# The reciprocal square root of a layer norm in nine VectorE steps in place of eleven

**Profile.** How to read it: one execution, slowest core, us unless ns; L and a number is a source line. 1 busy time by engine, 2 the same in 40 slices (tenths; PEclk the granted TensorE clock), 3 DMA queues, 4 the chain that set the end, 5 groups by cost and what they waited for, 6 DMA issues and landing times.

```text
span 2035.3 us, 27981 instructions
## 1 busy us (share of the span) xinstructions
PE 1903.8 (94%) x9880; PEld 1538.7 (76%) x9880; DVE 1213.9 (60%) x2890; ACT 951.3 (47%) x1916; POOL 437.5 (21%) x438
## 2 busy tenths in 40 slices
PE   6789999999989999999999999999899999999996
PEld 5566777677766777777777767778898988989875
DVE  4556665574664574575475566564566666666576
ACT  4344444343443443444354344333566666666553
POOL 2301001001001001100100100120455555555322
PEclk9889999999999999999999999999999999999998
DMA  7976246336245328326436434555688989988597
GB/s 280 370 259 215 66 146 225 122 115 228 90 160 200 112 93 271 133 83 220 145 125 207 138 103 156 167 223 165 182 251 252 256 252 260 255 252 250 136 274 184
DMA packets 137705, 387.67 MB, mean 190 GB/s; under 512 B 16848, under 2 KB 16992, under 8 KB 130656
## 3 DMA queue, kind: packets, MB, share of 16 engines
q0 software_dynamic: 49584, 203.33, 33.4%
q1 hardware_dynamic: 87552, 182.49, 27.4%
q10 hardware_dynamic: 432, 0.07, 0.0%
HBM read 281.08 MB, written 104.74 MB: 190 GB/s over the span
## 4 chain that ended last, share of the span: by engine, by line
PE 73%; DVE 11%; DMA 8%; ACT 4%; issue 3%; POOL 1%; SPq 1%; DVEq 0%; ACTq 0%; POOLq 0%
PE banks L749 20%; PE banks L751 19%; PE banks L750 19%; DMA moe_dn_raw<-w_dn,w_index 5%; PE banks L816 4%; PE banks L830 2%; PE banks L836 2%; PE banks L823 1%; DMA xT_lo<-xt_scratch 1%; DVE pair_stats L1143 1%; PE banks L782 1%; PE banks L937 1%; DVE probsT L1300 1%; PE banks L943 1%; PE banks L812 1%
## 5 line engine op out<-in xcount | busy, mean ns | idle before, releaser
L749 PE MATMUL banks<-xT_hi,ffn_gate_up_hi 128*128 128x512 f32 x704 | 298.9, 425 | 8.3 <-DMA xT_lo<-xt_scratch 6.4
L751 PE MATMUL banks<-xT_hi,ffn_gate_up_lo 128*128 128x512 f32 x704 | 277.7, 394 | 0.0
L750 PE MATMUL banks<-xT_lo,ffn_gate_up_hi 128*128 128x512 f32 x704 | 277.3, 394 | 0.0
L749 PE MATMUL banks<-moe_gu_hi,moe_xT_hi 128*128 128x352 f32 x568 | 197.1, 347 | 5.7 <-DVE moe_xT_lo L1455 5.7
L1015 ACT COPY q_one_head<-qT 32x128 f32<-32x128 f32 x512 | 151.1, 295 | 94.5 <-PE banks L816 89.2
L1448 DVE TENSOR_TENSOR moe_gu_lo<-moe_gu_raw,moe_gu_hi 128x704 fp32r<-128x704 f32 x156 | 135.8, 887 | 87.5 <-ACT moe_gu_hi L1072 81.6
L751 PE MATMUL banks<-moe_gu_hi,moe_xT_lo 128*128 128x352 f32 x568 | 183.8, 324 | 0.0
L750 PE MATMUL banks<-moe_gu_lo,moe_xT_hi 128*128 128x352 f32 x568 | 183.0, 322 | 0.0
L749 PEld LDWEIGHTS banks<-xT_hi,ffn_gate_up_hi 128*128 128x128 f32 x704 | 133.9, 190 | 52.3 <-issue 12.7
L750 PEld LDWEIGHTS banks<-xT_lo,ffn_gate_up_hi 128*128 128x128 f32 x704 | 134.1, 190 | 33.9 <-issue 9.1
L751 PEld LDWEIGHTS banks<-xT_hi,ffn_gate_up_lo 128*128 128x128 f32 x704 | 133.7, 190 | 29.1
(11 more groups left out here) (298 smaller groups left out, 4373.3 us busy)
## 6 DMA issues: line engine op xcount, KB each, us to landing
ffn_w_raw<-w_ffn SPq DMA_DIRECT2D x176, 384.0 KB
att_w_hi<-att_w_split SPq DMA_DIRECT2D x112, 256.0 KB, 3.7
att_w_lo<-att_w_split SPq DMA_DIRECT2D x112, 256.0 KB, 4.3
x_normed_by_expert<-x_normed POOLq DMA_DIRECT2D x26, 771.0 KB, 16.4
x_in<-x SPq DMA_DIRECT2D x32, 256.0 KB, 4.4
x<-x SPq DMA_DIRECT2D x32, 256.0 KB, 5.3
out<-x POOLq DMA_DIRECT2D x32, 256.0 KB, 2.6
fin_ffn_out<-ffn_out SPq DMA_DIRECT2D x32, 256.0 KB, 7.5
```

Source lines behind the costliest of these rows:

```text
L749: pe.matmul(out_ap, l_hi, r_hi, start=start, stop=False)
L750: pe.matmul(out_ap, l_hi, r_lo, start=False, stop=False)
L751: return pe.matmul(out_ap, l_lo, r_hi, start=False, stop=stop)
```

**Starting point.**

| what | before |
|---|---|
| median of 3 runs | 2029.71 us (2024.03 to 2031.78) |
| profiled execution: time, span | 2037.38 us, 2035.3 us |
| mean granted TensorE clock | 0.982 |
| TensorE busy | 1903.8 us (94%) |
| VectorE busy | 1213.9 us (60%), 2890 instructions |
| ScalarE busy | 951.3 us (47%) |
| GpSimd busy | 437.5 us (21%) |

**Reference program.**

```python
def _layernorm(x, axis=-1, eps=1e-05):
    m = jnp.mean(x, axis=axis, keepdims=True)
    v = jnp.var(x, axis=axis, keepdims=True)
    return (x - m) / jnp.sqrt(v + eps)

...
    x = x + _layernorm(_L0_attn_ref(_layernorm(x, axis=-1), ...), axis=-1)
    x = x + _layernorm(_L0_ffn_ref(_layernorm(x, axis=-1), ...), axis=-1)
    return x
```

**Change tried.** The starting guess and the first Newton step get fitted constants, and the second and third Newton steps become one step of third order: from t = y * y * (64/9) * var, y becomes y * (t * (t - 10/3) + 5), up to scale. With more than one column that is 2 + 3 + 2 + 2 = 9 steps in place of 2 + 3 * 3 = 11. The table of scale factors has three columns in place of four, so the first step writes 3n columns in place of 4n.

```diff
-RSQRT_GUESS = float(0x5F3759DF)
+RSQRT_GUESS = float(0x5F1FFFF9)
+RSQRT_FIRST = (2.38924456, 0.703952253)
+RSQRT_SCALE = (8 / 3 / RSQRT_FIRST[1]) ** 2
...
-            chain(ve, ve.scalar_tensor_tensor(out=vs, in0=var.unsqueeze(1).to_broadcast([P, 4, n]), scalar=EPS,
-                                              in1=newton[:, :].unsqueeze(2).to_broadcast([P, 4, n]), op0=ALU.add,
+            chain(ve, ve.scalar_tensor_tensor(out=vs, in0=var.unsqueeze(1).to_broadcast([P, 3, n]), scalar=EPS,
+                                              in1=newton[:, :].unsqueeze(2).to_broadcast([P, 3, n]), op0=ALU.add,
                                               op1=ALU.mult))
...
-            for i in range(3):
+            def y_squared_var(i):
                 if n == 1:
-                    chain(ve, ve.scalar_tensor_tensor(out=t, in0=y_, scalar=vs[:, i + 1, 0:1], in1=y_,
-                                                      op0=ALU.mult, op1=ALU.mult))
+                    chain(ve, ve.scalar_tensor_tensor(out=t, in0=y_, scalar=vs[:, i, 0:1], in1=y_, op0=ALU.mult, op1=ALU.mult))
                 else:
                     chain(ve, ve.tensor_tensor(t, y_, y_, ALU.mult))
-                    chain(ve, ve.tensor_tensor(t, t, vs[:, i + 1, :], ALU.mult))
-                chain(ve, ve.scalar_tensor_tensor(out=y_, in0=t, scalar=3.0, in1=y_, op0=ALU.add, op1=ALU.mult))
+                    chain(ve, ve.tensor_tensor(t, t, vs[:, i, :], ALU.mult))
+
+            y_squared_var(1)
+            chain(ve, ve.scalar_tensor_tensor(out=y_, in0=t, scalar=RSQRT_FIRST[0], in1=y_, op0=ALU.add, op1=ALU.mult))
+            y_squared_var(2)
+            chain(ve, ve.scalar_tensor_tensor(out=t, in0=t, scalar=-10.0 / 3.0, in1=t, op0=ALU.add, op1=ALU.mult))
+            chain(ve, ve.scalar_tensor_tensor(out=y_, in0=t, scalar=5.0, in1=y_, op0=ALU.add, op1=ALU.mult))
...
-        "newton": np.tile(np.array([64, -64, -16, -4], f), (P, 1)),
+        "newton": np.tile(np.array([RSQRT_SCALE, -RSQRT_SCALE, 64 / 9], f), (P, 1)),
```

More of the change, by code:

```diff
@@ L399, in build @@
         ident = sb("identity", [P])
-        newton = sb("newton", [4])
+        newton = sb("newton", [3])
         rank = sb("rank", [E])
@@ L445, in build @@
         nmv = sb("x_mean_var", [NC, 2], scope=phase1)
-        nvs = sb("x_var_scaled", [4, NC], scope=phase1)
+        nvs = sb("x_var_scaled", [3, NC], scope=phase1)
         nrstd, nrtmp = sb("x_rstd", [NC], scope=phase1), sb("x_rstd_tmp", [NC], scope=phase1)
@@ L449, in build @@
         pst, pmv = sb("pair_stats", [2, 6], scope=phase1), sb("pair_mean_var", [2, 2], scope=phase1)
-        pvs, prtmp = sb("pair_var_scaled", [4, 2], scope=phase1), sb("pair_rstd_tmp", [2], scope=phase1)
+        pvs, prtmp = sb("pair_var_scaled", [3, 2], scope=phase1), sb("pair_rstd_tmp", [2], scope=phase1)
         orstd, oshift = sb("projected_rstd", [2], scope=phase1), sb("projected_shift", [2], scope=phase1)
@@ L522, in build @@
         fmv = sb("fin_mean_var", [NCH, 2], scope=phase3)
-        fvs = sb("fin_var_scaled", [4, NCH], scope=phase3)
+        fvs = sb("fin_var_scaled", [3, NCH], scope=phase3)
         frstd, frtmp = sb("fin_rstd", [NCH], scope=phase3), sb("fin_rstd_tmp", [NCH], scope=phase3)
```

**Estimate beforehand.** TensorE was taken to bound the kernel, with 73% of the chain against VectorE's 11%. Pair calls' 6 us plus input and final calls' 2 us made 8 us, so 2022 us, between 2011 and 2031 us 8 times in 10.

**Outcome.** About level: a run takes 0.41% less time than it did.

| | before | after |
|---|---|---|
| median of 22 runs each | 2029.88 us (2023.71 to 2040.71) | 2021.64 us (2016.05 to 2026.55) |
| ratio of the runs | 1 | 0.9959, 95% interval 0.9951 to 0.9968 |
| profiled execution: time, span | 2037.38 us, 2035.3 us | 2020.69 us, 2018.9 us |
| mean granted TensorE clock in it | 0.982 | 0.984 |
| VectorE busy, instructions | 1213.9 us, 2890 | 1199.1 us, 2798 |

The kernel is 8.3 us faster (0.41% of 2029.88 us), with an interval of 6.5 to 9.9 us. VectorE lost 92 instructions, two in each of 46 calls, and 14.8 us of busy time.

The account below looks back on a forecast made before the run.

Parts of the forecast that it names:

- A call gets 0.4 us shorter: Each reciprocal square root on VectorE drops two dependent steps, each 0.17 us plus 0.02 us hand-over: about 0.4 us a call.
- At most 18 us, less because most calls are off the path: All 46 calls at 0.4 us save at most 18 us; only calls standing on the chain of waits pay.
- 15 of the 32 pair calls pay 6 us: Where masked scores queue behind a normaliser, some 15 pair calls (8 to 23) on the chain save 0.4 us each: 6 us.
- Calls on a block's input and in the final layer norms pay 2 us: Last two calls after the last matrix products, two shortly before, and perhaps one or two input calls: another 2 us.
- A wait's gain can be lost to the next releaser: TensorE's score waits, 26.9 us in 14 places, may lose part of their gain, yet each averages over 0.4 us.
- No transfer or wait on another engine moves: VectorE only loses two steps per reciprocal square root; nothing is added, and transfers and other engines' waits stay put.
- Slower by waits for transfers or a lower granted clock: Rival: shifted order makes TensorE wait for transfers or a lower clock elsewhere, about 2040 us; slower by over 0.5%: 0.06.

**Why the prediction was right.**

The main cause is the shorter pair calls. A call is one reciprocal square root, and a pair call is that of the layer norm of a pair of tiles. TensorE waits, mostly at the end of a block's attention, for masked scores which stand in VectorE's queue behind such a call, and each call became 0.4 us shorter. Nine steps in the 32 pair calls alone brought the kernel from 2030.49 us to 2021.67 us (ratio 0.9963, 0.995 to 0.9975); putting two idle steps back into every call of the new formula brought it back to 2030.25 us (ratio 1.000). The waits for the scores hold 4.4 of the 7.5 us that the ratio of the pair calls alone gives; how the rest comes from these calls isn't shown.

- *A call gets 0.4 us shorter.* Right: from the first step to the one behind the call, 2.33 us became 1.93 us, two steps of 0.17 us and two hand-overs of 0.02 us. The steps of two columns took 161 ns each before and after. The Trainium skill ("VectorE: DVE Perf Modes", section "Rules for kernel authors") says of chained operations to reduce their number and not their semaphores. The traces agree as to the number: two operations fewer are worth 0.4 us, of which only some 0.04 us is hand-over. No run takes the semaphores out alone.
- *At most 18 us, less because most calls are off the path.* Right: VectorE's busy time fell by 14.8 us, the time by 8.3 us (6.5 to 9.9).
- *15 of the 32 pair calls pay 6 us.* Near in the time, in part by luck: the pair calls alone gave 7.5 us (5.1 to 10.2). The count was too high for what the waits show. TensorE's wait for the masked scores shrank by 27.2 - 22.8 = 4.4 us with the pair calls alone, at eight places, two of which hold two calls: ten pair calls and not fifteen. Being on the inferred chain was not the same as paying. The other 3 us of the 7.5 (0.7 us at the low end of its interval) came by no step of the prediction.
- *Calls on a block's input and in the final layer norms pay 2 us.* Right in size, as far as it can be told: nine steps there alone gave 2.0 us, from 4.7 us gain to 0.6 us loss. Seen in the traces are 0.8 us of the last two calls, behind the last matrix product, and 0.4 us of one input call at 115 us.
- *A wait's gain can be lost to the next releaser.* Not with nine steps: 0.65 us of the typical wait of 1.1 us is left. With five steps in the pair calls six waits ended within 0.01 us of nothing, and a further 0.8 us a call bought only what was left of them; that kernel took 2012.43 us, 9.2 us less than the changed one.
- *No transfer or wait on another engine moves.* Not so in the traces. In the experts' stage TensorE's wait for the hidden values is 3.8 to 5.2 us in the three kernels with eleven steps in the pair calls and 1.7 to 2.4 us in the three with fewer. At one place of it ScalarE's wait for the transfer of the down weights went from 3.1 to 3.5 us to 0.8 to 1.2 us.
- *Slower by waits for transfers or a lower granted clock.* Not seen: the granted clock was 0.982 before, 0.984 after, and 0.984 with the two steps put back, where the whole gain was lost.

Two things stay open. The waits and the end of the kernel that got shorter hold about 4 + 0.8 us, and the medians 8.3 us (at least 6.5); with the pair calls alone it is 4.4 us of 7.5 us (at least 5.1). The shorter wait for the experts' hidden values is some 2 us of the rest, if single traces can be trusted so far, and why it got shorter isn't known. What is left isn't located: between single traces the experts' stage alone moves by several us, and it holds none of the changed calls. And what held up TensorE by 6.65 us at the start of six blocks in the one profiled execution of before isn't known; the kernel with eleven steps again had no such wait and nearly the same median as before (2030.25 and 2030.49 us), so it is no part of the gain.

**What to carry to other kernels.**

A chain of tiny dependent steps on an engine that is 60% busy pays where the bottleneck engine waits behind it: count the places where its wait ends in that queue, and the length of each wait is the most that a shorter chain can give there. These waits needn't hold the whole gain: here they held 4.4 of 7.5 us, and a wait for a transfer in a stage without any changed call got shorter too. A difference of two single traces can be twice that of the medians; before a wait that vanished is called the gain, make a kernel with the old length and the new code, and see whether time and wait come back together.

**What the runs showed of the hardware.**

In the profiled execution of before, ScalarE's first eviction of the attention output started 0.74 to 1.81 us after the profile's modelled end of TensorE's products in six blocks; at nearly all other places, and at these places in the five other traces, it was 0.07 to 0.1 us. ScalarE had been idle for 9 to 11 us and waited for TensorE's semaphore alone, whose update was recorded that late. No run shows what delays it.
